# The second layer's eight units become four over the first half of time and four over the second half

## The chip, the cores and the metric

The kernel runs on all 8 cores of one Trainium2 chip. Cores work alone: core 2b + h computes half h of the 64 frequency columns of batch element b. The metric is the device time in microseconds (us) of the slowest core. The five engines of a core that appear here are TensorE (PE in the profile, with its weight loads as PEld), VectorE (DVE), ScalarE (ACT), GpSimd (POOL) and SyncE (SP), whose queue issues most of the DMAs.

## The reference, cut to what matters

The input x has 4 batches, 32 channels, T = 128 time steps and Q = 64 columns. Two layers of the same kind follow each other; the first ("intra") runs its recurrence along Q, the second ("inter") along T.

```python
def _gla(x, ...):                     # x: sequences, length L, 64 features
    q, k, v = x @ Wq * Dk ** (-0.5), x @ Wk, x @ Wv
    gk = log_sigmoid(x @ Wg1 @ Wg2) / 32.0
    # chunks of 32; a causal product inside the chunk, a state between chunks
    o = o / sqrt(mean(o * o) + EPS) * gn          # per head, 4 heads of 32
    return (o * silu(x @ Wr)) @ Wo
u = ln(x) over channels;  y = deconv1d(_gla(unfold(u along Q))) + x
u = ln(y) over channels;  z = deconv1d(_gla(unfold(u along T))) + y
```

A chunked linear attention with gates is the same as one causal product over the whole sequence: score(t, s) is q(t) times the decay from s to t times k(s), for s <= t. The kernel computes it in that form. Both decays come from running sums of the gate, one that multiplies q and one that multiplies k.

## The kernel before

A core owns 128 time steps of 32 columns. Both layers are cut into 8 units of 512 own tokens. A unit of the first layer covers 16 lines in time and is made of two half-units of 512 tokens each (a window of 32 columns before the own ones is computed too). A unit of the second layer (units 8 to 15, half-units 16 to 23) covers 4 own columns with all 128 time steps, so it needs the first layer's result at every time step. Half-unit 16 can therefore start only after the whole first layer is done.

The steps of one half-unit are: `project_z` (gate) and `project_v` on TensorE; `gate_exp`, `gate_log` on ScalarE with `cap_gate`, `max_gate`, `split_gate_hi` on VectorE between and behind them; `split_gate_lo` on GpSimd; `sum_gate` on TensorE; `decay_exp_q`, `decay_exp_k` and `copy_v` on ScalarE; `project_q`, `project_k` on TensorE; `decay_q`, `decay_k` on VectorE. For a unit there follow `project_r`, `scores1(g, x)` for two pairs of heads (x = 0, 1), each with `mask_scores(g, x)` on VectorE over 128x1024 numbers, `attend1`, `square_o`, `mean_square`, `log_ms`, `factor_log`, `factor`, `out_r`, and at last `gated_out` on GpSimd (or `last_out` on VectorE for the last unit of a layer). All matmuls of scores, attention, squares and heads are in float32 and show as two records each in the trace; the projections are float16 with a high and a low part of the weights.

When groups of units are done (`PIECES`), `head0` or `head1` multiplies by the output weights, and `store` adds bias and residual on VectorE. In the first layer `store(0)` to `store(3)` write Y, and `mean_x`, `center`, `square_x`, `var_x`, `log_x`, `exp_x`, `norm_x`, `split_hi`, `split_lo` for chunks 4 to 7 turn it into the second layer's input U1. SyncE's `load_group` then moves U1 into the token buffers F (4 of them). In the second layer `head1(5)` to `head1(8)` handle units 12, 13, 14, 15 one by one, and their `store` is four instructions on 32 partitions each.

What sets the order is written out by hand: each engine has one long list of calls, which it runs strictly in that order, with semaphore waits at the head of each call. `keep_clock(count, bank)` is defined before but not called; it issues float32 matmuls of 128x128 by 128 columns whose result is thrown away.

Inside a scores call of the second layer (line 900) each matmul has a stationary operand of 32 rows and 128 columns (32 features, 128 keys) and streams 128 queries; the two heads of a pair lie in two different groups of 32 rows.

Of the kernel before, what the change touches and what calls it, by code (L numbers as in the profile page):

```python
# [16 lines left out]
ALU = mybir.AluOpType  # L17
# [28 lines left out]
CHUNKS1 = (((0, 1, 2, 3), (0, QL)), ((4, 5), (0, QL)), ((6, 7), (0, QL // 2)), ((6, 7), (QL // 2, QL)))  # L46
LN0, LN1 = 4, len(CHUNKS1)
LNW = (TL // LN0 * POS,) * LN0 + tuple(len(c) * (TL // 2) * (q1 - q0) for c, (q0, q1) in CHUNKS1)
TAIL = len(PIECES[0]) * T // G0
# [10 lines left out]
CONST_COLS = (P, 2 * OWN, P, P)  # L60
# [3 lines left out]
def constants(half):  # L64

    out = []
    s, t = np.meshgrid(np.arange(P), np.arange(P), indexing="ij")
    scale = (DH ** -0.5) / UW ** 2
    for seq in (WIN, T):
        same = (s // seq) == (t // seq)  # L70
        mid = (t // seq) * seq + seq // 2 - 1
        after = same & (s > mid) & (s <= t)
        before = same & (s <= mid) & (s > t)
        out.append((before.astype(np.float64) - after) / GATE_DIV)
        if seq == WIN:
            key, window = s[:, :2 * OWN] % WIN, s[:, :2 * OWN] // WIN
            query, of_window = OWN + t[:, :2 * OWN] % OWN, t[:, :2 * OWN] // OWN
            first = OWN if half == 0 else 1
            out.append(((window == of_window) & (key <= query) & (key >= first)) * scale)
        else:  # L80
            out.append((same & (s <= t)) * scale)
    return np.concatenate(out, axis=1).astype(np.float32)
# [10 lines left out]
def units_with(kh):  # L93

    return kh + 1 if kh < KH0 else 2 * (group_of(kh) + 1)
# [6 lines left out]
def build(nc, x, xres, const, layers, out):  # L102
    ctx = ExitStack()
    with ctx:  # L104
# [6 lines left out]
        def ring(name, count, shape, dt=F32):  # L111
# [6 lines left out]
        Z = sb("Z", [P, QL * T])  # L118
        CONST = sb("CONST", [P, CONST_AT[-1]])
        ones32 = sb("ones32", [P, P])  # L120
        tri = ring("tri", 2, [P, P], F16)
        mask0 = CONST[:, CONST_AT[1]:CONST_AT[2]]
        mask1 = CONST[:, CONST_AT[3]:CONST_AT[4]]
# [13 lines left out]
        U1 = [sb(f"U1{a}", [P, QL * T + 2], F16) for a in ("hi", "lo")]  # L137
# [11 lines left out]
        Qbd = ring("Qbd", 2, [P, H, S])  # L149
        AT = [ring(f"AT{m}", 2, [P, 2 * S]) for m in range(2)]  # L150
# [20 lines left out]
        wg_done, head_done, wraw_ready, whi_ready, w_ready, gb_ready, e_ready, tri_ready = (  # L171
            [sem(f"{k}{n}") for n in range(2)] for k in
            ("wg_done", "head_done", "wraw_ready", "whi_ready", "w_ready", "gb_ready", "e_ready", "tri_ready"))
# [17 lines left out]
        last_og_ready = sem("last_og_ready")  # L191
# [15 lines left out]
        def own_columns(c, t):  # L207

            groups, (q0, q1) = CHUNKS1[c - LN0]
# [886 lines left out]
```

## Time and profile before

| what | value |
|---|---|
| time, median of 3 runs | 187.54 us (186.83 to 187.98) |
| profiled execution, its own time | 186.25 us |
| its span, slowest core | 184.5 us (cores: 181.6 to 184.5) |
| mean granted TensorE clock of the cores | 0.950 to 0.974 |
| busy: PE / DVE / ACT / POOL | 158.7 / 151.4 / 134.2 / 50.5 us |
| first layer, roughly | 15 to 105 us of the span |
| between the layers | 105 to 119.7 us |
| second layer's units | 119.7 to 180 us |

A busy share is the time in which at least one instruction of that engine is in flight. Matmuls are pipelined: a record's duration contains a fixed latency, so the distance from one call's start to the next call's start is the better price of a call than its length. On ScalarE and VectorE too the start of one instruction lies a little before the recorded end of the one before it.

### The profile page before, as it was taken

The numbers are of one execution on the slowest core, as the hardware profiler recorded it, in microseconds if no ns is written. First come the engines' busy times: TensorE is split into PE (matmuls) and PEld (weight loads), VectorE is DVE, ScalarE is ACT, GpSimd is POOL, SyncE is SP. The second block draws the span as 40 slices with busy tenths as digits, with TensorE's granted clock in tenths as the row PEclk, the third lists the DMA queues.
The fourth block names the chain that finished last, engine by engine and source line by source line (L and its number), as shares of the span: only waits on it lengthen the run. The fifth ranks groups of instructions, "written<-read, shape, count | busy, mean of one in ns | idle before, by whom it ended". The sixth has DMA issues, their size and how long they took to land. (4 is left out here: it accounts for less than half of the span.)

```text
span 184.5 us, 5873 instructions; the slowest of 8 cores (181.6 to 184.5 us)
## 1 busy us (share of the span) xinstructions
PE 158.7 (86%) x2264; PEld 112.0 (61%) x2264; DVE 151.4 (82%) x272; ACT 134.2 (73%) x257; POOL 50.5 (27%) x49
## 2 busy tenths in 40 slices
PE   1986989999779799999999828799999999999940
PEld 1655767777457668774775427576676666656620
DVE  1379799999958889998698954799989898777995
ACT  2289799998939499896669574879877766864750
POOL 7500042222405253445102200222052326112220
PEclk9998899999999999999999975999999999999995
DMA  5911413332153144300110011100010000001011
GB/s 131 236 66 34 79 28 65 72 54 36 46 89 68 46 64 125 91 21 11 50 32 4 2 21 52 32 16 24 22 32 21 7 4 0 5 5 57 0 31 29
DMA packets 21596, 8.34 MB, mean 45 GB/s; under 512 B 17280, under 2 KB 20448, under 8 KB 21568
## 3 DMA queue, kind: packets, MB, share of 16 engines
q1 hardware_dynamic: 20976, 7.27, 17.5%
q0 software_dynamic: 176, 0.35, 0.8%
q10 hardware_dynamic: 416, 0.35, 0.8%
q8 instruction: 18, 0.29, 0.7%
q14 instruction: 10, 0.08, 0.2%
HBM read 2.52 MB, written 0.52 MB: 16 GB/s over the span
## 5 line engine op out<-in xcount | busy, mean ns | idle before, releaser
L345 POOL TENSOR_TENSOR gate_lo<-gate,gate_hi 128x512 f16<-128x512 f32 x22 | 26.6, 1210 | 83.7 <-DVE gate_hi L607 83.7
L353 POOL TENSOR_TENSOR og<-o_r,fac 128x512 f32<-128x512 f32 x14 | 17.9, 1278 | 42.6 <-ACT fac L481 19.7
L649 DVE TENSOR_TENSOR AT<-pAO,CONST 128x1024 f32<-128x1024 f32 x16 | 19.5, 1220 | 3.6 <-PE pAO L900 3.3
L402 ACT ACTIVATE gexp<-pGV 128x512 f32<-128x512 f32 x24 | 14.5, 603 | 9.4 <-PE pGV L806 9.2
L805 PE MATMUL pGV<-Whi,F 128*128 128x128 f16 x96 | 14.4, 230 | 8.0 <-DVE F L563 4.7
L600 DVE SCALAR_TENSOR_TENSOR gate<-pGV,gln 128x512 f32<-128x512 f32 x24 | 16.5, 687 | 4.1 <-ACT gln L414 3.9
L900 PE MATMUL pAO<-QI,ki 32*128 32x128 f32 x256 | 18.6, 282 | 0.9 <-DVE AT L649 0.7
L643 DVE TENSOR_TENSOR AT<-pAO,CONST 128x1024 f32<-128x1024 f32 x16 | 19.3, 1217 | 0.0
L866 PE MATMUL pAO<-Qbd,ki 128*64 128x128 f32 x256 | 16.8, 278 | 2.7 <-DMA Qbd<-QI 2.6
L900 PEld LDWEIGHTS pAO<-QI,ki 32*128 32x128 f32 x256 | 15.6, 186 | 5.7 <-issue 3.9
L635 DVE TENSOR_TENSOR ki<-pQK,ek 128x512 f32<-128x512 f32 x24 | 16.4, 685 | 2.1 <-ACT ek L431 1.6
L805 PEld LDWEIGHTS pGV<-Whi,F 128*128 128x128 f16 x96 | 9.7, 102 | 13.1 <-issue 9.5
L414 ACT ACTIVATE gln<-gcap 128x512 f32<-128x512 f32 x24 | 15.2, 632 | 2.3 <-DVE gcap L593 2.2
L866 PEld LDWEIGHTS pAO<-Qbd,ki 128*64 128x64 f32 x256 | 13.7, 136 | 5.0 <-DMA Qbd<-QI 4.0
L821 PE MATMUL pQK<-F,Whi 128*128 128x512 f16 (+1 forms) x48 | 16.7, 351 | 0.0
L822 PE MATMUL pQK<-F,Wlo 128*128 128x512 f16 (+1 forms) x48 | 16.6, 349 | 0.0
L425 ACT ACTIVATE eq<-pC 128x256 f32<-128x256 f32 (+1 forms) x24 | 10.8, 450 | 6.8 <-PE pC L853 6.8
L593 DVE TENSOR_SCALAR gcap<-gexp 128x512 f32<-128x512 f32 x24 | 10.2, 427 | 5.9 <-ACT gexp L402 5.7
L815 PE MATMUL pGV<-Whi,F 128*128 128x128 f16 x96 | 14.1, 227 | 0.9 <-ACT v L408 0.9
L806 PE MATMUL pGV<-Wlo,F 128*128 128x128 f16 x96 | 14.5, 231 | 0.0
L408 ACT ACTIVATE v<-pGV 128x512 f32<-128x512 f32 x24 | 14.4, 599 | 0.0
L431 ACT ACTIVATE ek<-pC 128x512 f32<-128x512 f32 x24 | 14.3, 594 | 0.0
(135 smaller groups left out, 395.1 us busy)
## 6 DMA issues: line engine op xcount, KB each, us to landing
Qbd<-QI SPq DMA_DIRECT2D x64, 32.0 KB, 1.9
X<-in_x SPq DMA_DIRECT2D x4, 260.0 KB, 6.0
F<-U0hi SPq DMA_DIRECT2D x14, 64.0 KB, 2.4
F<-U0lo SPq DMA_DIRECT2D x14, 64.0 KB, 2.5
XRES<-in_xres SPq DMA_DIRECT2D x1, 512.0 KB, 4.3
F<-U1hi SPq DMA_DIRECT2D x14, 32.0 KB, 1.9
F<-U1lo SPq DMA_DIRECT2D x14, 32.0 KB, 1.9
Wraw<-in_proj ACTq DMA_DIRECT2D x1, 256.0 KB, 7.4
```

The source lines that it names most:

```text
L345: nc.gpsimd.tensor_tensor(gate_lo[kh % 2][:], gate[kh % 2][:], gate_hi[kh % 2][:], ALU.subtract).then_inc(gate_lo_ready, 1)
L353: nc.gpsimd.tensor_tensor(og[:, g % PG, :], o_r[g % 2][:], fac[:], ALU.mult).then_inc(og_ready, 1)
L414: nc.scalar.activation(gln[kh % 2][:], gcap[kh % 2][:], ACT.Ln, bias=1.0).then_inc(gln_ready, 1)
L600: nc.vector.scalar_tensor_tensor(gate[kh % 2][:], pGV[:, 0], -1.0 / UW, gln[kh % 2][:], ALU.mult, ALU.max).then_inc(gate_ready, 1)
L635: nc.vector.tensor_tensor(ki[kh % NK][:], pK, ek[kh % 2][:], ALU.mult).then_inc(ki_ready, 1)
L643: nc.vector.tensor_tensor(to[:].rearrange("p (a w q) -> p a w q", w=2, q=OWN), pA[:, x, :].rearrange("p (a q) -> p a q", q=OWN).unsqueeze( ...
L649: nc.vector.tensor_tensor(to[:].rearrange("p (a t) -> p a t", t=P), pA.rearrange("p x (j t) -> p (x j) t", t=P), mask1.unsqueeze(1).broadc ...
L805: nc.tensor.matmul(pGV[:, 0, j], tok, Whi[n][:, 0, :], start=True, stop=False)
L821: nc.tensor.matmul(to, Whi[n][:, m, :], moving, start=True, stop=False)
L822: return nc.tensor.matmul(to, Wlo[n][:, m, :], moving, start=False, stop=True)
L866: a = nc.tensor.matmul(pA[w * WIN:(w + 1) * WIN, x, j * H * OWN:(j + 1) * H * OWN], ki[kh % NK][:, line * WIN:(line + 1) * WIN], Qbd[g % 2 ...
L900: a = nc.tensor.matmul(pA[:, i, t], ki[kh % NK][r, t], QI[g % 2][r, t], start=True, stop=True)
```

## The change

Nothing of the arithmetic's meaning changes. The second layer is cut another way:

- Four **early** units (8 to 11, half-units 16 to 19): unit b covers the 8 own columns of channel block b at time steps 0 to 63. They need only chunk 4 of the normalized Y, the first half of time. Four **late** units (12 to 15, half-units 20 to 23): time steps 64 to 127 of the same columns, with the keys and values of both halves. The first half's keys and values are kept (KI1, in the space of X and Qbd, and v).
- `scores_early(g)`: 32 matmuls with a stationary operand of 32 rows by 64 columns and 64 queries, then one `mask_scores` instead of two. `scores_late(g, x)`: 16 matmuls per call with a stationary operand of 32 rows by 128 columns and 64 queries, where `scores1` had 8 with 128 queries. `attend_early` and `attend_late`: 32 matmuls with 64 queries instead of 16 with 128. The early forms wait in the middle for TensorE's own first half (`first_heads`, `first_lines`).
- `copy_v` of the second layer becomes two instructions of 64 partitions each. `keep_edges` and `copy_shared` are new, small, on ScalarE.
- Late outputs: `residual_late` adds Y by 8 matmuls into the output bank, `head_late` follows with 4 small and 8 larger ones, and `store` is one instruction 128x130 instead of four of 32x128.
- XRES is loaded from GpSimd's queue instead of SyncE's. The constants grow from 448 to 672 columns.
- All five lists are written anew, also for the first layer, and `keep_clock` is called 21 times: 9 matmuls near the start and 12 between the layers.

```diff
-CHUNKS1 = (((0, 1, 2, 3), (0, QL)), ((4, 5), (0, QL)), ((6, 7), (0, QL // 2)), ((6, 7), (QL // 2, QL)))
+CHUNKS1 = ((0, 1, 2, 3), (4, 5), (6,), (7,))
+HALF = T // 2
+NA = G1 // 2
+OUT_A, OUT_B = QL * (HALF - 1), 2 * (HALF + 1)
...
             def copy_v(kh):
                 act.wait_ge(v_done, kh + 1)
+                if kh >= KH0:
...
+                    for w in range(2):
+                        rows = slice(w * HALF, w * HALF + HALF)
+                        to = v[2 * b + (w ^ late)][rows]
+                        nc.scalar.activation(to[:, ::-1, :] if late else to, pGV[rows, 1], ACT.Copy, scale=1.0 / UW).then_inc(v_ready, 1)
+                    return
...
-                    for j in range(TILES):
-                        r = slice(sg * S + j * T, sg * S + (j + 1) * T)
-                        last = nc.vector.scalar_tensor_tensor(Z[rows, r], pOut[p][C * j:C * j + C, 0:T], cols[1][rows, 2:3],
-                                                              Y[rows, r], ALU.add, ALU.add)
...
+                    last = nc.vector.tensor_scalar(ZB[:, p - HEADS0 - 1, :], pOut[p][:, 0:OUT_B], cols[1][:, 2:3], None, ALU.add)
...
+                pe.wait_ge(at_ready, masks_before(g, 0))
+                for x in range(2):
+                    if x == 1:
+                        pe.wait_ge(first_heads, kh - KH0 + 1)
+                    for q in range(QL):
+                        w = q % 2
+                        for i in range(2):
+                            r = slice(DH * (2 * x + i), DH * (2 * x + i + 1))
+                            at = (x * TILES + q // 2) * HALF
+                            a = nc.tensor.matmul(pA[w * HALF:(w + 1) * HALF, i, at:at + HALF],
+                                                 keys[r, q, w * HALF:(w + 1) * HALF], QI[kh % 2][r, q * HALF:(q + 1) * HALF],
+                                                 start=True, stop=True)
+                    a.then_inc(a_done if x == 1 else first_heads, 1)
+
+            def scores_late(g, x):
...
                 for j in range(TILES):
-                    t = slice(j * P, (j + 1) * P)
-                    for i in range(2):
-                        r = slice(DH * (2 * x + i), DH * (2 * x + i + 1))
-                        a = nc.tensor.matmul(pA[:, i, t], ki[kh % NK][r, t], QI[g % 2][r, t], start=True, stop=True)
+                    for w in range(2):
+                        for i in range(2):
+                            r, at = slice(DH * (2 * x + i), DH * (2 * x + i + 1)), (2 * j + w) * HALF
+                            a = nc.tensor.matmul(pA[:, i, at:at + HALF], keys[r, TILES - 1 - j, 1 - w], QI[kh % 2][r, at:at + HALF],
+                                                 start=True, stop=True)
                 a.then_inc(a_done, 1)
...
+            def residual_late(p):
+
+                b = p - HEADS0 - 1
+                for j in range(TILES):
+                    for w in range(2):
+                        q = QL - 1 - 2 * j - w
+                        line = Y[C * b:C * b + C, q * T + HALF - 1:(q + 1) * T]
+                        nc.tensor.matmul(pOut[p][C * j:C * j + C, w * (HALF + 1):(w + 1) * (HALF + 1)], unit32[C * b:C * b + C, :],
+                                         line, start=w == 0, stop=False, skip_group_check=True)
```

The lists move work at three places. First TensorE at the end of the first layer. Before, both halves of the last attention (line 885) and all heads (line 940) come ahead of the first projection of the second layer (lines 805, 806).

```order
L885 MATMUL pAO<-AT,v 32x64 x32
L940 MATMUL pGV<-og,E 32x256 x4
...
L923 MATMUL pC<-osq,ones 128x512
L773 MATMUL pQK<-Y,ones 128x256
L940 MATMUL pQK<-og,E 32x128 x4
...
L773 MATMUL pQK<-xsq,ones 128x256
L773 MATMUL pGV<-Y,ones 128x128
L773 MATMUL pAO<-Y,ones 128x128
L773 MATMUL pGV<-xsq,ones 128x128
L805 MATMUL pGV<-Whi,F 128x128
```

In the changed kernel the last attention is line 944, heads are line 1044, `keep_clock` is line 828, `mean_x` and `var_x` are line 832, and the first projection is line 864.

```order
L832 MATMUL pQK<-xsq,ones 128x256
L828 MATMUL pAO<-ones 128x128
L832 MATMUL pGV<-Y,ones 128x128
L828 MATMUL pAO<-ones 128x128
L944 MATMUL pAO<-AT,v 32x64 x16
L832 MATMUL pGV<-xsq,ones 128x128
L944 MATMUL pAO<-AT,v 32x64 x16
L864 MATMUL pGV<-Whi,F 128x128
```

The last unit's mean square, the last head and the mean and variance of the last chunk of Y now stand behind the first projections of half-unit 16, with `keep_clock` between them; of the chunks, three of four are still ahead.

The second place is the end of TensorE's list: before, units 14 and 15 with scores (line 900), attention (line 914) and heads (line 953).

```order
L900 MATMUL pAO<-QI,ki 128x128 x8
L914 MATMUL pAO<-AT,v 32x128 x16
L953 MATMUL pGV<-og,E 32x127 x8
L900 MATMUL pAO<-QI,ki 128x128 x8
L923 MATMUL pQK<-osq,ones 128x512
L914 MATMUL pAO<-AT,v 32x128 x16
```

And in the changed kernel (line 980 `scores_late`, 1018 `attend_late`, 1064 `residual_late`, 1077 and 1082 `head_late`):

```order
L980 MATMUL pAO<-QI,Qbd 128x64 x16
L1064 MATMUL pGV<-Y,CONST 32x65 x8
L1018 MATMUL pAO<-AT,v 32x64 x32
L980 MATMUL pAO<-QI,Qbd 128x64 x16
L1064 MATMUL pGV<-Y,CONST 32x65 x8
L1027 MATMUL pQK<-osq,ones 128x512
L1018 MATMUL pAO<-AT,v 32x64 x32
L1077 MATMUL pGV<-ogE,E 32x2 x4
L1082 MATMUL pGV<-og,E 32x2x64 x8
```

Each scores call has twice the matmuls with half the queries and the same stationary shape, and the residual's matmuls come between.

The third place is the end of VectorE's list, before (line 704 is `store`):

```order
L704 SCALAR_TENSOR_TENSOR Z<-pGV,cols,Y 32x128 x4
L678 TENSOR_TENSOR o_silu<-o_r,rln 128x512
L685 TENSOR_TENSOR og<-o_silu,fac_ln 128x512
L704 SCALAR_TENSOR_TENSOR Z<-pGV,cols,Y 32x128 x4
L704 SCALAR_TENSOR_TENSOR Z<-pQK,cols,Y 32x128 x4
```

and in the changed kernel:

```order
L741 TENSOR_TENSOR o_silu<-o_r,rln 128x512
L770 TENSOR_SCALAR ZB<-pGV,cols 128x130
L750 TENSOR_TENSOR og<-o_silu,fac_ln 128x512
L770 TENSOR_SCALAR ZB<-pGV,cols 128x130
L770 TENSOR_SCALAR ZB<-pQK,cols 128x130
```

Each store is one instruction, and the one for unit 13 stands behind `o_silu` instead of ahead of it.

## Rows read from the trace of the kernel before

**Rows 1.** The page: the span and the granted clock in 40 slices.
```profile
span 184.5 us, 5873 instructions; the slowest of 8 cores (181.6 to 184.5 us)
PEclk9998899999999999999999975999999999999995
```

**Rows 2.** Stretches: length, busy us (instructions) of PE, PEld, DVE, ACT, POOL; clock.
```profile
105.00:119.70 14.70, 10.03 (x90) 7.39 (x81) 8.75 (x21) 9.34 (x22) 1.16 (x1) 0.77 0.14 33
119.70:176.90 57.20, 54.62 (x748) 36.75 (x746) 50.05 (x78) 41.90 (x79) 15.39 (x13) 1.00 0.06 17
```

**Rows 3.** PE's timeline between the layers: start us, us, line, tiles, records.
```profile
95.51 1.97 PE L866 MATMUL pAO<-Qbd,ki 128*64 128x128 f32 x32
97.41 1.12 PE L923 MATMUL pC<-osq,ones 128*128 128x512 f32 x2
98.46 1.26 PE L885 MATMUL pAO<-AT,v 128*32 128x64 f32 x64
99.55 1.57 PE L940 MATMUL pGV<-og,E 128*32 128x256 f32 x24
...
102.51 0.70 PE L773 MATMUL pQK<-Y,ones 128*128 128x256 f32 x2 [0.34 <-DVE Y L695]
103.14 0.90 PE L940 MATMUL pQK<-og,E 128*32 128x128 f32 x24
...
107.01 0.49 PE L773 MATMUL pGV<-xsq,ones 128*128 128x128 f32 x2 [0.50 <-ACT xsq L372]
110.26 0.27 PE L805 MATMUL pGV<-Whi,F 128*128 128x128 f16 x1 [2.76 <-DVE F L563]
...
119.70 1.16 PE L900 MATMUL pAO<-QI,ki 32*128 32x128 f32 x16
```

**Rows 4.** PE's timeline: calls of attention and scores in the second layer.
```profile
124.81 1.08 PE L914 MATMUL pAO<-AT,v 128*32 128x128 f32 x32
126.01 1.16 PE L900 MATMUL pAO<-QI,ki 32*128 32x128 f32 x16
127.10 0.39 PE L821 MATMUL pC<-F,Whi 128*128 128x512 f16 x1
```

**Rows 5.** PE's timeline: two attention calls of the first layer, 64 queries a matmul.
```profile
93.94 1.10 PE L885 MATMUL pAO<-AT,v 128*32 128x64 f32 x64
94.97 0.28 PE L821 MATMUL pC<-F,Whi 128*128 128x256 f16 x1
```

**Rows 6.** One line's records: duration ns min/median/max (L763 near 15.9 us; L885, L900).
```profile
L763 PEld LDWEIGHTS pAO<-Whead x2: 182/184/186, 15.9 to 16.0; 64*128 64x128 f32 x2
L763 PE MATMUL pAO<-Whead x2: 272/296/320, 15.9 to 16.0; 64*128 64x64 f32 x2
L885 PE MATMUL pAO<-AT,v x64: 219/219/243, 93.9 to 94.8; 128*32 128x64 f32 x64
L900 PEld LDWEIGHTS pAO<-QI,ki x256: 181/187/187, 119.7 to 172.1; 32*128 32x128 f32 x128
```

**Rows 7.** PEld's timeline: both weight loads of L763, from first start to last end.
```profile
15.88 0.29 PEld L763 LDWEIGHTS pAO<-Whead 64*128 64x128 f32 x2
```

**Rows 8.** Groups of instructions by line: busy us, mean ns.
```profile
L649 DVE TENSOR_TENSOR AT<-pAO,CONST 128x1024 f32<-128x1024 f32 x16 | 19.5, 1220 | 3.6 <-PE pAO L900 3.3
L408 ACT ACTIVATE v<-pGV 128x512 f32<-128x512 f32 x24 | 14.4, 599 | 0.0
```

**Rows 9.** Timelines of ACT and DVE at the end.
```profile
177.66 0.63 ACT L481 ACTIVATE fac_ln<-msln 128x512 f32<-128x512 f32 x1
176.54 1.43 DVE L704 SCALAR_TENSOR_TENSOR Z<-pGV,cols,Y 32x128 f32<-32x128 f32 x4
178.00 0.69 DVE L678 TENSOR_TENSOR o_silu<-o_r,rln 128x512 f32<-128x512 f32 x1
178.78 0.69 DVE L685 TENSOR_TENSOR og<-o_silu,fac_ln 128x512 f32<-128x512 f32 x1
180.97 1.45 DVE L704 SCALAR_TENSOR_TENSOR Z<-pQK,cols,Y 32x128 f32<-32x128 f32 x4
```

More of the change, by code:

```diff
@@ L68, in constants @@
     scale = (DH ** -0.5) / UW ** 2
[L69 to L81, printed above, removed]
+    same = s // WIN == t // WIN
+    mid = (t // WIN) * WIN + WIN // 2 - 1
+    after = same & (s > mid) & (s <= t)
+    before = same & (s <= mid) & (s > t)
+    out.append((before.astype(np.float64) - after) / GATE_DIV)
+    key, window = s[:, :2 * OWN] % WIN, s[:, :2 * OWN] // WIN
+    query, of_window = OWN + t[:, :2 * OWN] % OWN, t[:, :2 * OWN] // OWN
+    first = OWN if half == 0 else 1
+    out.append(((window == of_window) & (key <= query) & (key >= first)) * scale)
+    same = s // HALF == t // HALF
+    out.append((same & (s > t)).astype(np.float64) / GATE_DIV)
+    out.append(-(same & (s <= t)).astype(np.float64) / GATE_DIV)
+    key, query = s % HALF, t % HALF
+    out.append(((key <= query) & (key > 0))[:, :HALF] * scale)
+    out.append(np.where(s // HALF == t // HALF, key <= query, key > 0) * scale)
+    out.append((s[:, :C] % C == t[:, :C]).astype(np.float64))
     return np.concatenate(out, axis=1).astype(np.float32)
@@ new lines, in scores_late, with attend_early @@
+                a.then_inc(a_done, 1)
+            def attend_early(g):
+                kh, b = halves_of(g)[0], g - G0
+                m = masks_before(g, 0)
+                pe.wait_ge(at_ready, m + 1)
+                pe.wait_ge(v_ready, KH0 + 2 * (b + 1))
+                if ends_layer(g - 1):
+                    pe.wait_ge(o_r_ready, g)
+                else:
+                    pe.wait_ge(msln_ready, g)
+                for w in range(2):
+                    if w == 1:
+                        pe.wait_ge(first_lines, b + 1)
+                    for j in range(TILES):
+                        for h in range(H):
+                            r, q = slice(DH * h, DH * h + DH), (2 * j + w) * HALF
+                            a0 = (h % 2 * 2 * TILES + h // 2 * TILES + j) * HALF
+                            o = nc.tensor.matmul(pO[r, q:q + HALF], v[2 * b + w][w * HALF:(w + 1) * HALF, j, r],
+                                                 AT[m // 2 % 2][m % 2][w * HALF:(w + 1) * HALF, a0:a0 + HALF], start=True, stop=True)
+                    o.then_inc(att_done if w == 1 else first_lines, 1)
@@ new lines, in head_late @@
+            def head_late(p):
+                b = p - HEADS0 - 1
+                if last_of_layer(PIECES[p][-1]):
+                    pe.wait_ge(last_og_ready, 2)
+                else:
+                    pe.wait_ge(og_ready, logs_before(PIECES[p][-1]) + 1)
+                pe.wait_ge(edge_ready, 1)
+                for j in range(TILES):
+                    o = pOut[p][C * j:C * j + C, 0:OUT_B].rearrange("p (q t) -> p q t", q=2)
+                    nc.tensor.matmul(o[:, :, 0], E[1][:, 1, :], ogE[:, b, 2 * j:2 * j + 2], start=False, stop=False, skip_group_check=True)
+                for k in range(KS):
+                    for j in range(TILES):
+                        o = pOut[p][C * j:C * j + C, 0:OUT_B].rearrange("p (q t) -> p q t", q=2)
+                        seqs = og[:, b, :].rearrange("p (q t) -> p q t", q=QL)[:, 2 * j:2 * j + 2, :]
+                        last = nc.tensor.matmul(o[:, :, k:k + HALF], E[1][:, k, :], seqs, start=False, stop=k == KS - 1, skip_group_check=True)
@@ L1089 @@
            for k, a in in_maps[0].items()}
[L1090 removed]
+    out = nc.dram_tensor("out", (P, OUT_A + NA * OUT_B), F32, kind="ExternalOutput").ap()
     layers = [{k: aps[f"in_{k}{n}"] for k in W_NAMES} for n in range(2)]
```

503 lines of the change are left out of this document (284 added, 219 removed).

## The prediction

> **What bounds the kernel now.** I read the page first: a span of 184.5 us, and a granted TensorE clock that is full except in a few slices: the first ones, the last, and slices 23 and 24 (counted from 0, 4.6 us each, so 106 to 115 us), where the digits are 7 and 5, which is the lower level of 1.2 GHz for some 7 us [rows 1]. The stretches say what lies there: between 105.0 and 119.7 us PE is busy 10.03 of 14.70 us at a mean clock of 0.77 and VectorE 8.75, so nobody is full [rows 2]. In the timeline of that stretch the last scores call of the first layer starts at 96.5 (half of the row of two calls at 95.51), PE then has heads and statistics of Y, idles 2.76 us ahead of 110.26, where the first projection of the second layer starts, and reaches the second layer's first scores at 119.70 [rows 3]. This is latency: each unit of the second layer needs every time step of the first.
>
> From 119.7 to 176.9 us PE is busy 54.62 of 57.20 us, VectorE 50.05, ScalarE 41.90 [rows 2]. So in the second layer TensorE is the nearest to a bound, with 2.6 us of idle time, and what I add to it counts nearly in full.
>
> The profiled execution took 186.25 us, 1.75 over its span; the median of the runs is 187.54, which is 1.29 above that. I sum changes against the span and apply the same difference to the median.
>
> **The change part by part.**
>
> *Start and first layer.* Same work in a new order, `norm_x(1)` behind the first half-unit's copies, 9 kept-clock matmuls. I take -0.8 us, about one 128x512 VectorE instruction taken out ahead of the first projection (the o_silu row has 0.69 [rows 9]). Bounds: -2.0 and +1.0, since I can't price a rewritten order of 85 us, and the constants' load, half as large again, goes ahead of two loads of x.
>
> *Between the layers.* In the new list, behind the first half of the last scores call, PE has a mean square (1.12), a head (1.57), the other half of the scores (0.98), a mean (0.70), a head (0.90), a variance (0.70), mean and variance of a smaller chunk (0.49 each), the last attention in two halves (1.26) and five kept-clock matmuls (priced like 0.25 each, from the 0.49 of the two-record group of that size at 107.01): 9.4 us [rows 3]. Neighbours overlap by about 0.1 us each, so 8.4. From 96.5 that is 104.9 for the first projection, less 0.8 from the start: 104.1, instead of 110.26. One step of norm and one `split_lo` now stand ahead of the last masks on VectorE, which costs about 0.7 of that: 104.9. From there to the first scores it takes 9.44 us now [rows 3], of which gate sum, exp, cap, log, max and the hand-offs are a chain; at full clock the 8 projection records (spaced 0.11 at the low clock, 0.055 at the full one) save 0.4. So first scores at 113.9 instead of 119.70: -5.8 in all, of which -0.8 was counted, hence **-5.0**. Bounds: -8 (chain filled better) and -1 (see the third rival). What is late next is the chunks of the late half; their mean, variance and splits (mean 0.49, variance 0.49) move behind the first scores or beside them: counted below.
>
> *Scores, late.* A call now lasts 1.09 us from start to the next call (126.01 to 127.10) for 16 records, 8 in each of two row groups [rows 4], so 0.112 us per record of a group, with a fill of 0.2. In the late form a call has 32 records, 16 in each group, that stream half as long but load the same 128 columns. Does the load or the stream set the pace? The two records of line 763 tell: 64x128 stationary, 64 columns streamed. The first and second load last 182 and 186 ns and together 0.29 us, so the second starts 0.10 to 0.11 us after the first [rows 6, 7], while 64 streamed columns of float32 need 56 ns or so in a stream (line 885: 64 records in four groups in 1.03 us, 0.064 each of a group with its fill [rows 5]). And the second matmul there lasts 272 ns where one behind a 32-column load lasts 219 [rows 6]: 53 ns of waiting for weights. So the load sets the pace: 16 x 0.107 + 0.2 = 1.91 us a call, +0.82 over 1.09; eight calls, **+6.6**. Bounds: +0 (streams set the pace) and +13 (loads and streams of a row group don't overlap: 16 x (0.107 + 0.053) + 0.2 = 2.76).
>
> The page "TensorE: Matmul & The Clock Gate" of the Trainium skill (section "Part 3: Packing small matmuls") says that a weight load overlaps matmuls in flight only when the row group differs. By that rule the upper bound would be the price, and the forecast 6.8 us later. The trace disagrees: a scores call of 8 loads and 8 streams of 0.107 in each row group would last over 1.7 us, and lasts 1.09 [rows 4].
>
> *Scores, early.* 32 matmuls of 32x64, four at a time: 16 records a group of 0.056, 0.9 us, plus two fills of 0.2 and one wait for TensorE's own result. That wait has no row; from below it is nothing, from above the 219 ns of a whole record [rows 6]; I take 0.2. 1.5 instead of 2 x 1.09: -0.68, four units, **-2.7**. Bounds: -3.5, -1.5.
>
> *Attention.* Early: 32 matmuls of 64 queries, two runs of 16 (0.515 each by line 885 [rows 5]) plus a fill and the same kind of wait: 1.45 instead of about 1.0 [rows 4]: **+1.8** for four. Late: the same streamed columns, 0.
>
> *Heads and residual.* Per late unit 8 + 4 small matmuls more, about 0.45 us by the spacing of line 885; two of four units lie ahead of the end, with a mean or variance now behind the first scores (0.5): **+1.4**. Sum on TensorE in the second layer: 6.6 - 2.7 + 1.8 + 1.4 = **+7.1**.
>
> *VectorE and ScalarE in the second layer.* Four masks of 1.22 us go, -4.9; ScalarE gets four times two more `copy_v` pieces, 8 x 0.60 = +4.8 [rows 8]. Both lie beside TensorE's work: 45 and 47 us against 64. I give **-0.8** for a third of TensorE's 2.6 us of idle time. If that cover is gone (VectorE the true bound), -4.9 replaces +7.1 in part, the second rival. The XRES load on GpSimd's queue and F loads in 128-byte pieces cost nothing: GpSimd is busy 15.39 of 57.20 [rows 2], and four token buffers run ahead.
>
> *The end.* `store` of unit 13 (1.43) stands ahead of `o_silu` now; the factor is ready at 178.29 and `og` starts at 178.78 [rows 9]: -0.4. Behind `og` (179.47) the span has 5.0 us: a head (about 0.9 with hand-offs), four stores of a late unit's 0.36 after the other unit's four, and the output's DMA, 2.1 from 182.43. With one store of about 0.25 it is 0.05 + 0.9 + 0.25 + 2.1 = 3.3: -1.7. Together **-2.1**.
>
> **Sum:** -0.8 - 5.0 + 7.1 - 0.8 - 2.1 = **-1.6 us**: span 182.9, profiled execution 184.6, median 185.9. A measurement of this kernel can tell about 1% from no change, so 185.66 and 189.42 are the edges of "same".
>
> **Rivals.**
>
> 1. *The loads are hidden or cheaper.* If the two row groups or the reorder of loads make the late call 1.09 to 1.3 us, the sum loses 5 to 6.6: 179.3 to 181. For it: in the row of line 900 loads of 187 ns come every 0.07 [rows 4, 6], so loads do overlap each other. Against: the wait of 53 ns in line 763. 16%.
>
> 2. *VectorE bounds the second layer.* It is busy 50.05 of 57.20 [rows 2], and the masks stand in a chain with the scores. Then the four masks and short stores count (-4.9 and more) and half of the +7.1 hides: 187.54 - 0.8 - 5.0 - 4.9 + 3.5 - 2.1 = 178.2; with less of it 181. Against: PE's 95%. 12%.
>
> 3. *The hole between the layers stays, slower than before.* PE's list puts mean, head and variance ahead of the last attention, and each waits for the one before over VectorE, ScalarE and GpSimd (head 2 for the gated output, mean 6 for its store). If each of five hand-offs costs 0.8 us more than I took, the first projection starts at 109, the gain is 1, and the sum is +2.4: 189.9; if the clock falls there too, its 7 us at half speed cost 2 more. It decides from a first projection later than about 107. 20%.
>
> 4. *Loads and streams serial in a row group* (the upper bound of a late call): +6.8 on the sum, 192.7. 3%.
>
> **Numbers.** My own case gets 49%, with a spread of about 1.5 us around 185.9, so half same, most of the rest faster. Faster than 185.66: 0.22 of my case, 0.16 and 0.11 of the first two rivals, together 0.49; slower than 189.42: 0.18 of the third, 0.03 of the fourth, 0.01 of mine, 0.22; same 0.29. The range takes in the first two rivals and the near half of the third: 178.5 to 190.0.
>
> **What would show it.** In the changed kernel's profile: the first second-layer projection at 103 to 106 us of the span and no slice of low clock there; a `scores_late` call of 1.8 to 2.0 us of 32 records and a `scores_early` call near 1.5 of 64; PE over 93% busy from the first scores to the last mean square, VectorE near 75%; the last `og` to the end of the span in 3.3 us. A late call of 1.1 us, a first projection after 107, or VectorE fuller than PE in the second layer would make the forecast wrong.

## The result, and the profile after

The changed kernel takes 190.43 us (median of 19 runs), the kernel before 187.15 in the same comparison. The ratio is **1.0075** [1.0048, 1.0101]: slower by 0.75%, 1.4 us, where 1.6 us less was forecast. The ratio lies inside the 1% that the prediction took for "same", and the seven runs behind it (187.3 to 189.7) inside its range, whose end the median of all runs is just above; but the likeliest case had the other sign. The ratio rests on the seven quickest of the 19 runs and leaves out not only the four (194.5 to 195.8) in which cores ran at a mean clock of 0.92 to 0.93, as cores 2 and 3 did in the profile below, but also eight (189.9 to 191.8) with no core below 0.94, so that 1.4 us is rather the least that the change costs: with these eight the median is 189.9, 2.8 us above the kernel before.

The changed kernel's cores agree less with each other. In those seven runs the mean of the eight spans is 184.1 us and the slowest core, which sets the time, takes 186.8, 2.7 more. The kernel before, as it was run again beside the experiments, has a mean of 183.1 to 183.5 and a slowest core of 184.5 to 185.4, 1.4 to 1.9 more. The spans of the profiled run (cores 2 and 3 are not read):

```profile
core 0: 185.4 us, clock 0.976
core 1: 186.3 us, clock 0.962
...
core 4: 186.7 us, clock 0.960
core 5: 190.0 us, clock 0.952
core 6: 188.0 us, clock 0.963
core 7: 182.9 us, clock 0.971
```

Core 7 took the 182.9 us of the forecast; core 5 took 7 more. Begin with core 7. Its page's clock:

```profile
PEclk9999699999999999999999999999999579999999
```

And three stretches (length, busy us and instructions of PE, PEld, DVE, ACT, POOL, clock):

```profile
104.70:114.00 9.30, 9.02 (x118) 7.35 (x114) 8.06 (x17) 9.15 (x19) 1.16 (x1) 1.00 0.22 38
114.00:177.20 63.20, 61.64 (x1298) 44.44 (x1299) 47.00 (x76) 47.48 (x92) 15.52 (x13) 0.95 0.08 16
141.60:148.20 6.60, 6.60 (x45) 4.90 (x43) 4.09 (x7) 3.01 (x6) 1.49 (x2) 0.50 0.01 2
```

Between the layers the clock is full now, where [rows 2] had 0.77. But the late part, all at full clock before [rows 1, 2], has 6.6 us at 0.50, the level of 1.2 GHz. TensorE's timeline of this core, places that answer to [rows 3, 4]:

```profile
104.66 0.23 PE L864 MATMUL pGV<-Whi,F 128*128 128x128 f16 x1
...
114.04 1.48 PE L963 MATMUL pAO<-QI,X 32*64 32x64 f32 x64
...
137.30 2.00 PE L980 MATMUL pAO<-QI,X 32*128 32x64 f32 x32
139.23 1.39 PE L1000 MATMUL pAO<-AT,v 64*32 64x64 f32 x64
140.62 2.89 PE L980 MATMUL pAO<-QI,X 32*128 32x64 f32 x32
143.44 0.29 PE L911 MATMUL pC<-tri,gate_hi 128*128 128x128 f16 x1
```

The first projection of the second layer starts at 104.66 (110.26 before), its first scores at 114.04. A late score call lasts 1.93 us (137.30 to 139.23); the next one, at 140.62, runs into the low clock and takes 2.82. Core 1 has its first stretch of low clock before any late score call, of which the first starts at 142.44:

```profile
138.20:141.40 3.20, 3.20 (x19) 2.18 (x17) 3.16 (x5) 1.25 (x3) 1.53 (x1) 0.50 0.07 13
```

```profile
142.44 2.00 PE L980 MATMUL pAO<-QI,X 32*128 32x64 f32 x32
```

Core 5, in the first layer:

```profile
67.69 1.10 PE L944 MATMUL pAO<-AT,v 128*32 128x64 f32 x64
71.77 1.09 PE L925 MATMUL pAO<-Qbd,ki 128*64 128x128 f32 x16 [2.98 <-DMA Qbd<-QI]
75.81 1.97 PE L925 MATMUL pAO<-Qbd,ki 128*64 128x128 f32 x16 [2.94 <-DMA Qbd<-QI]
77.71 0.29 PE L911 MATMUL pC<-tri,gate_hi 128*128 128x128 f16 x1
```

Two score calls wait 3 us each for their spread queries, a DMA; behind them the records last 0.29 instead of 0.22 us and the call 1.97 instead of 1.09, since the clock has fallen at 73. SyncE's queue in front of those waits shows why (start, us from the first issue to the end of the last, count):

```profile
58.82 1.64 SPq L336 DMA_DIRECT2D Qbd<-QI x1
60.49 1.29 SPq L326 DMA_DIRECT2D F<-U0hi x2
61.84 1.28 SPq L326 DMA_DIRECT2D F<-U0lo x2
63.23 13.32 SPq L336 DMA_DIRECT2D Qbd<-QI x15
```

The tokens of unit 7 (`load_group(7)`) now stand ahead of `spread_q(8)`; before they stood behind it. The queue is issuing without a pause from 58.8 to 76.5, and the issues of `Qbd` take 0.89 us each on this core.

The path of a typical core, medians over the cores of each profiled run, without cores 2 and 3 of the changed kernel's (us of the span; "late part" is the first scores of the second layer to the end of the last mean square; e1, the changed kernel but for one load, stands in for it where all eight cores are to be read). Each row is one execution:

| | first L2 projection | late part | cores with low clock between 120 and 160 us | ratio to before |
|---|---|---|---|---|
| before | 109.7 | 57.0 | 0 of 8 | |
| changed | 108.1 | 63.3 | 6 of 6 | 1.0075 |
| e1 XRES load back | 106.1 | 63.1 | 8 of 8 | 1.0094 |
| e2 before, calls split | 108.3 | 62.9 | 1 of 8 | 1.033 |
| e3 no kept clock | 106.8 | 65.7 | 8 of 8 | 1.0267 |
| e4 half the keys | 106.4 | 54.5 | 0 of 8 | 0.9692 |
| e5 keys halved | 106.7 | 56.4 | 1 of 8 | 0.9718 |
| e6 queue order | 104.6 | 62.4 | 7 of 8 | 1.0045 |
| e7 kept clock added | 106.0 | 65.4 | 8 of 8 | 1.0183 |
| e8 e5 and e6 | 104.0 | 56.2 | 4 of 8 | **0.9699** |
| e9 e6, calls apart | 105.2 | 61.8 | 5 of 8 | |
| e10 e8, calls apart | 104.7 | 56.1 | 0 of 8 | 0.9682 |
| e11 e8, filled | 104.8 | 63.0 | 4 of 8 | 1.0016 |
| e12 e2, filled | 108.6 | 69.9 | 0 of 8 | 1.0707 |

### The profile page after: what moved, and what is told of

It reads as the page before. It is cut to its first block, busy times and chain, and to the rows that moved or that the text cites. A ratio compares the mean times of both kernels' runs of the same rounds, so it can differ in the third digit from the quotient of the medians.

```text
span 194.0 us, 7171 instructions; the slowest of 8 cores (182.9 to 194.0 us)
## 1 busy us (share of the span) xinstructions
PE 177.7 (92%) x2914; PEld 131.1 (68%) x2914; DVE 145.9 (75%) x257; ACT 138.6 (71%) x267; POOL 51.5 (27%) x49
## 4 chain that ended last, share of the span: by engine, by line
PE 50%; SPq 16%; ACT 11%; issue 8%; DMA 7%; DVE 6%; ACTq 0%; DVEq 0%
PE pAO L980 11%; SPq L336 9%; SPq L326 7%; PE pAO L1027 4%; DMA Qbd<-QI 3%; PE pAO L1018 3%; PE pAO L925 3%; PE pAO L1000 2%; PE pQK L880 2%; DMA F<-UL 2%; PE pQK L1027 2%; DMA X<-in_x 2%; PE pAO L833 2%; PE pAO L944 2%; PE pQK L881 2%
## 5 line engine op out<-in xcount | busy, mean ns | idle before, releaser
L384 POOL TENSOR_TENSOR og<-o_r,fac 128x512 f32<-128x512 f32 x14 | 18.6, 1329 | 48.7 <-ACT fac L521 38.7
L712 DVE TENSOR_TENSOR AT<-pAO,CONST 128x1024 f32<-128x1024 f32 x12 | 14.7, 1221 | 11.0 <-PE pAO L980 11.0
L705 DVE TENSOR_TENSOR AT<-pAO,CONST 128x1024 f32<-128x1024 f32 x16 | 19.5, 1219 | 1.4 <-PE pAO L925 1.4
L502 ACT ACTIVATE osq<-pAO 128x512 f32<-128x512 f32 x16 | 9.6, 600 | 11.6 <-PE pAO L1018 8.2
L465 ACT ACTIVATE eq<-pC 128x256 f32<-128x256 f32 (+1 forms) x24 | 10.9, 454 | 9.1 <-PE pC L912 8.9
L454 ACT ACTIVATE gln<-gcap 128x512 f32<-128x512 f32 x24 | 15.2, 635 | 2.5 <-DVE gcap L644 2.5
L864 PE MATMUL pGV<-Whi,F 128*128 128x128 f16 x96 | 13.3, 219 | 3.5 <-DVE F L614 2.4
L679 DVE TENSOR_TENSOR QI<-pQK,eq 128x256 f32<-128x256 f32 (+1 forms) x24 | 12.1, 506 | 3.5 <-ACT eq L465 3.0
L911 PE MATMUL pC<-tri,gate_hi 128*128 128x128 f16 x96 | 14.1, 227 | 0.5 <-DVE gate_lo L665 0.5
L912 PE MATMUL pC<-tri,gate_lo 128*128 128x128 f16 x96 | 14.2, 227 | 0.0
L864 PEld LDWEIGHTS pGV<-Whi,F 128*128 128x128 f16 x96 | 9.1, 97 | 7.2 <-issue 2.6
L727 DVE TENSOR_TENSOR o_r<-pAO,r_raw 128x512 f32<-128x512 f32 x16 | 11.0, 687 | 3.9 <-ACT osq L502 3.7
L1027 PE MATMUL pAO<-osq,ones 128*128 128x512 f32 x24 | 13.7, 656 | 0.1
L874 PE MATMUL pGV<-Whi,F 128*128 128x128 f16 x96 | 13.6, 222 | 0.0
```

The costliest lines, as they stand in the source:

```text
L384: nc.gpsimd.tensor_tensor(og[:, g % PG, :], o_r[g % 2][:], fac[:], ALU.mult).then_inc(og_ready, 1)
L454: nc.scalar.activation(gln[kh % 2][:], gcap[kh % 2][:], ACT.Ln, bias=1.0).then_inc(gln_ready, 1)
L705: nc.vector.tensor_tensor(to[:].rearrange("p (a w q) -> p a w q", w=2, q=OWN), pA[:, x, :].rearrange("p (a q) -> p a q", q=OWN).unsqueeze( ...
L864: nc.tensor.matmul(pGV[:, 0, j], tok, Whi[n][:, 0, :], start=True, stop=False)
L1027: nc.tensor.matmul(p_ms(g), ones32[:], osq[:], start=True, stop=True).then_inc(ms_done, 1)
```

## The experiments

### First layer: which edit made the queries late

**e1.** The XRES load is on SyncE's queue behind `spread_q(9)` again, as in the kernel before.

> The changed kernel with the XRES load back on SyncE's queue, behind spread_q(9), as in the kernel before. Theory A (the load from GpSimd's queue lands together with the moves of Q in some cores and delays them; PE idles twice near 68 to 76 us and its clock falls at 73 in half of the cores): the slowest core gets 2 to 4 us shorter, no low clock near 73 us, time 185 to 187. Rival (the moves are late because SyncE's queue itself has the token load of unit 7 ahead of them; XRES is not to blame): the waits near 70 us stay or grow, as XRES now takes 0.6 us more of that queue, time within 1 us of the changed kernel's 188.6 (its undisturbed runs).

Measured 188.85 us, 1.0094 [1.0053, 1.0135]: as the changed kernel. The waits for queries between 55 and 95 us stay at 2.6 us a core in the median (before: 1.2; changed: 3.1 over its six cores). One core has a low clock near 73 us, where the changed kernel had four. The ratio shows no gain, so the moved residual load is not what costs the time; whether it adds to the waits, one profile can't tell.

**e6.** The tokens of unit 7 behind both spreads, one spread further back than the kernel before had them (there `load_group(7)` stood between `spread_q(8)` and `spread_q(9)`):

```diff
-            load_group(5); load_group(6); spread_q(6); spread_q(7); load_group(7); spread_q(8); spread_q(9); spread_q(10)
+            load_group(5); load_group(6); spread_q(6); spread_q(7); spread_q(8); spread_q(9); load_group(7); spread_q(10)
```

> The changed kernel with the tokens of unit 7 loaded behind the spreading of units 8 and 9 on SyncE's queue instead of ahead of it. Theory A (the order on this queue makes TensorE wait for the spread queries near 70 us of the span, on some cores up to 6 us in all, and the clock falls to its low level behind the longest of these waits, near 73): the waits for the queries fall to 1 to 2 us in all on every core, no low clock near 73, the slowest core ends 1 to 3 us earlier, 186 to 188 us. Rival B (the tokens of unit 7 come late in their place, or the waits are of single transfers that take long whatever stands ahead of them): waits remain, 188 to 190 us.

On core 5 of this run, the same queue:

```profile
58.28 8.24 SPq L336 DMA_DIRECT2D Qbd<-QI x9
66.56 1.29 SPq L326 DMA_DIRECT2D F<-U0hi x2
67.90 1.29 SPq L326 DMA_DIRECT2D F<-U0lo x2
69.30 6.51 SPq L336 DMA_DIRECT2D Qbd<-QI x8
```

The waits fall to 1.3 us in the median and 2.0 at most (they were up to 6.3), no core has a low clock near 73, and the first projection of the second layer comes at 104.6 in the median, 103.0 to 106.1 over the cores, where the changed kernel had 104.7 to 111.5. The other rows of the table agree: with this queue order (e6, e8 to e11) the medians are 104.0 to 105.2, and in the six without it (changed, e1, e3, e4, e5, e7) 106.0 to 108.1. On the path theory A holds, though a low clock of 3.4 us near 78 us remains on five of the 32 cores of e8 to e11. In the time little of it arrives: 188.97 us, 1.0045 [1.0002, 1.0088] against 1.0075, intervals that overlap; the mean of the cores is 183.3 against 184.1, the slowest 186.1 against 186.8. The slowest core is now one of the three with the longest low clock in the late part.

### Late score calls: what a record costs

**e2.** The kernel before, with the score matmuls of its last four units cut in two along the queries, as the changed kernel has them; same result.

```diff
+                    parts = 2 if g >= G0 + 4 else 1
+                    for w in range(parts):
+                        u = slice(j * P + w * P // parts, j * P + (w + 1) * P // parts)
...
-                            a = nc.tensor.matmul(pA[:, i, t], ki[kh % NK][r, t], QI[g % 2][r, t], start=True, stop=True)
+                                a = nc.tensor.matmul(pA[:, i, u], ki[kh % NK][r, t], QI[g % 2][r, u], start=True, stop=True)
```

> The kernel before, with each score matmul of its last four units (line 900) written as two of 64 queries with the same 128 keys; the result is the same. If the loads of 128 columns set the pace (theory A), a call grows from 1.09 to about 1.93 us, eight calls, +6.7 us if TensorE bounds this stretch, and more if the granted clock falls in it: 193 to 197. If streams set the pace and the change's late form was dear for another reason: a call stays near 1.1 to 1.2 us and the time within 1 us of 187.2.

```profile
148.78 2.00 PE L903 MATMUL pAO<-QI,ki 32*128 32x64 f32 x32 [0.37 <-DVE AT L649]
150.71 0.54 PE L917 MATMUL pAO<-AT,v 128*32 128x128 f32 x12
```

1.93 us from call to next, 1.09 before [rows 4]; 192.71 us, 1.033 [1.0271, 1.0389]. The same columns stream, and records and loads are twice as many; by the ratio the eight calls cost 6.2 us. Whether it is the loads or the number of records, e4 and e5 separate.

**e4.** The changed kernel, whose late scores load only the first 64 of each 128 keys (the scores of the others are left out).

> The changed kernel with scores_late loading only the first 64 of its 128 keys (the scores of the other 64 keys are left out). Theory A (loads set the pace of late scores, and with it TensorE the pace of the late units): a call falls from 1.93 to 1.0 to 1.1 us, eight calls, -5 to -7 us, and the low clock near 142 us goes, another 3 us less: 179 to 182. Rival (another engine or the chain of masks bounds the late units): calls shorten, the time falls by 2 us or less. Rival on the clock: it falls near 142 whatever the load is.

```profile
138.71 1.15 PE L980 MATMUL pAO<-QI,X 32*64 32x64 f32 x32
139.79 1.39 PE L1000 MATMUL pAO<-AT,v 64*32 64x64 f32 x64
```

1.08 us a call, ratio 0.9692 [0.9598, 0.9785]. The late part falls by 8.6 us against e1's; the calls account for 6.8 (8 x 0.85), and no core has a low clock there any more, which is the likely rest. The ratio rests on two runs (179.85 and 181.95).

**e5.** All keys, in two stationary halves whose outputs go to different partitions; same result.

```diff
-                            a = nc.tensor.matmul(pA[:, i, at:at + HALF], keys[r, TILES - 1 - j, 1 - w], ...
+                            for b in range(2):
+                                s = slice(b * HALF, (b + 1) * HALF)
+                                a = nc.tensor.matmul(pA[s, i, at:at + HALF], keys[r, TILES - 1 - j, 1 - w, s], ...
```

> The changed kernel with each score matmul of the late units cut into two stationary halves of 64 keys, each writing 64 of the 128 output partitions; same result, 64 instead of 32 records a call, each loading half the columns. Run with half the keys left out, a late call lasted 1.08 us instead of 1.93. Theory A (a record's pace is its load of 128 columns, and loads to different parts of the array run beside each other): the call falls to 1.0 to 1.3 us, eight calls give 5 to 7 us, the low-clock stretch near 142 us of the span may go with them, so 180 to 183 us. Rival B (the engine's queue issues records one after another and their number sets the pace, so halves cost as much as wholes): the call stays at 1.8 us or more and the time at 188 to 191. Rival C: the call shortens but VectorE's masks then bound the second layer, 183 to 186.

**e8.** e5 and e6 together.

> Both edits together: the late score matmuls cut into two halves of 64 keys, and the tokens of unit 7 loaded behind the spreading of units 8 and 9. If both theories A hold, 178 to 182 us, below the kernel before (187.2) as well as the changed one; if only the cut works, 180 to 183; if neither does, 188 or more.

e5 takes 181.87 us (0.9718 [0.9658, 0.9779]), e8 181.83 (0.9699 [0.9648, 0.9751]; mean of the cores 176.3): faster than the kernel before by 3%. From e8's fastest core:

```profile
135.31 1.16 PE L982 MATMUL pAO<-QI,X 32*64 32x64 f32 x64
136.40 1.39 PE L1002 MATMUL pAO<-AT,v 64*32 64x64 f32 x64
```

and its late part as a stretch:

```profile
112.10:166.80 54.70, 52.02 (x1553) 35.40 (x1555) 47.86 (x76) 46.92 (x92) 15.72 (x13) 1.00 0.09 19
```

64 records, the same keys and queries, in 1.09 us instead of 1.93. So the number of records isn't the price (rival B falls); the columns loaded one after another into one part of the array are. VectorE is at 47.86 of 54.70: it doesn't bound yet (rival C).

### The clock in the late part

In e6's profiled run cores differ in little else. First scores to last mean square: 59.8 us on core 1, which has no low clock; 61.3 to 63.1 on the four with one of 3.4 us; 62.9 to 64.8 on the three with 6.8. So 6.8 us of it cost some 3.9, of which half speed accounts for 3.4; only one core is without. The stretch of core 1 for [rows 2] to stand against:

```profile
112.40:172.20 59.80, 58.32 (x1289) 42.06 (x1292) 47.74 (x76) 47.14 (x92) 15.61 (x13) 1.00 0.08 16
```

**e3.** Without any kept-clock matmul.

> The changed kernel with no keep_clock matmul at all (21 fewer). If they hold the clock between the layers, the clock falls there for 3.4 to 6.8 us as in the kernel before, first projection of the second layer 0 to 1 us earlier, first scores 1 to 3 us later, time +1 to +3. Rival: they only take TensorE's time, the chain of gates sets the pace, time the same or 1 us less.

191.82 us, 1.0267 [1.0195, 1.0339]. Core 0, the page's clock and then the stretch between the layers:

```profile
PEclk9998599999999999999999999997599579999998
```

```profile
107.00:116.40 9.40, 7.59 (x109) 5.27 (x102) 8.13 (x17) 9.25 (x19) 1.16 (x1) 1.00 0.22 38
```

The clock between the layers is full without them, with TensorE busy 7.59 of 9.40 us, and falls twice later. The kept-clock matmuls that I counted in that stretch aren't what holds it there; they matter for what comes 10 to 40 us later, in a way that I can't read from the traces. On six of the eight cores the first fall comes at 125.0 to 133.1 us, some 10 us or more before that core's first late score call (140.1 to 143.6): the late calls can't be its cause.

**e7.** Two kept-clock matmuls ahead of each score call of unit 12 (128 columns each, 0.23 us apart; the text on record says 512, which is wrong).

```diff
+                if g == G0 + NA:
+                    keep_clock(2, pA[:, 0])
```

> The changed kernel with two kept-clock matmuls of 512 columns ahead of each of the two score calls of unit 12, where the granted clock falls for 6.8 us near 142 us of the span on nearly every core. They cost about 0.4 us each call, 0.8 in all. Theory A (the clock falls for what TensorE does in the calls just before, many short records behind long loads, and denser columns there hold it): the low stretch goes, worth about 3.2 us, net -2.4 us, 186 to 187. Rival B (four such matmuls don't change it, or the low stretch only moves): +0.8 us, 189 to 190.

1.0183 [1.0103, 1.0264], from two runs (189.1 and 191.2): some 2 us above the changed kernel, of which the added matmuls are 0.9, and more than theory B's +0.8. Low stretches between 120 and 160 us sum to 3.4 to 10.2 us a core, 65 us over the eight, where e1 has 51. Dense columns ahead of the long calls don't hold the clock.

**e9, e10.** The second score call of unit 12 is moved behind `project_v(21)`, on top of e6 and on top of e8.

```diff
-scores_late(12, 0); attend_early(11); scores_late(12, 1)
-            sum_gate(21, 12); project_k(21); mean_square(11); project_v(21); project_z(23); ...
+scores_late(12, 0); attend_early(11)
+            sum_gate(21, 12); project_k(21); mean_square(11); project_v(21); scores_late(12, 1); project_z(23); ...
```

> The changed kernel with unit 7's tokens loaded behind the spreading of units 8 and 9 (as in the run before) and, new here, the two score calls of unit 12 taken apart: a gate sum, two projections and a mean square (about 2.3 us) now stand between the early attention of unit 11 and the second call. Nothing is added or left out. In the run with the first edit alone the clock was low for 3.4 or 6.8 us from 141 to 145 us on seven of eight cores. Theory A (the clock falls because two calls paced by their loads follow each other with only 1.4 us between them; in the kernel before with halved score calls such calls stood further apart, and it didn't fall): the low stretch goes on most cores, -1.5 to -3 us against the run with the first edit alone (188.97), 186 to 187.5. Rival B (a single such call is enough, or another part of the second layer makes it fall): low stretches stay on six or more cores, perhaps moved by some us, 188 to 190.

> The version with halved keys in the late score calls and the moved load of unit 7's tokens, with the two score calls of unit 12 taken apart as well. There the clock fell on four of eight cores between 133 and 140 us, for 3.4 or 6.8 us. Theory A: no low stretch there, 180 to 181 us instead of 181.8. Rival B: as it was, 181.5 to 182.5, or 0.5 us more because the second score call, its mask and the attention of unit 12 come later.

e9: five cores with 3.4 us each, 17 us in all where e6 had 34; three cores have none there. All five falls begin before the moved call starts (138.5 to 143.2 against 142.4 to 147.4 us), so two such calls close together are not needed. It has no ratio (its runs spread from 184.56 to 205.99), and in time it is inconclusive. e10: no low stretch between 120 and 160 us where e8 had four (one core has 3.4 us at 167), but 181.51 us, 0.9682 [0.9644, 0.972], as e8: the late part is 56.1, while e8's cores without low clock had 54.7 to 55.6, so the moved call costs about 1 us. That it holds the clock is not shown: on three of e8's four cores the fall (133.5 to 137.3) comes before that core's first late call, which e10 doesn't touch.

**e11, e12.** Is it that TensorE has no pauses any more? Kept-clock matmuls fill the pauses: four ahead of each late call of e8 (calls as long as the changed kernel's, but dense), two ahead of each second-layer score call of e2.

> The version with halved keys and moved load (181.8 us), with four kept-clock matmuls (128 columns each, 0.23 us apart) ahead of each of the eight late score calls, so that a call with them lasts the 2.0 us that the load-bound call of the changed kernel lasts, but is filled with dense columns; same result. It asks what makes the clock fall near 142 us of the span. Theory A (the slow loads: calls in which few columns stream): no low stretch in the second layer, the eight calls cost 0.9 us each, 187 to 188.5 us, sum of the second layer's scores to the last mean square near 61 us. Theory B (the engine is without a pause from 114 us on, whatever it streams; the kernel with halved keys had pauses of 1.9 us in that stretch and the changed one 0.9): the clock falls for 3.4 to 10 us between 135 and 150 us on most cores, 189.5 to 193 us.

> The kernel before with the score calls of its last four units halved along their queries (192.7 us; calls of 1.93 us as in the changed kernel, no low stretch in the second layer on seven of eight cores, TensorE busy 96%), with two kept-clock matmuls ahead of each of the sixteen score calls of the second layer, 0.45 us a call, which takes nearly all of the engine's pauses; same result. Theory A (slow loads make the clock fall): no more low stretches than without them, and up to 5 to 7 us for the matmuls, 197 to 200 us. Theory B (an engine without pauses makes it fall): low stretches of 3.4 to 10 us between 125 and 165 us on most cores, 200 to 205 us.

e11 186.81 us, 1.0016 [0.9981, 1.0051], low for 3.4 us on four cores, as many as e8, and on all four before the first late call (falls at 133.3 to 135.3, calls from 138.9 on): theory A's time and less, though not its "no low stretch". e12 199.74 us, 1.0707 [1.0659, 1.0754], core 2, the page's clock and the late part:

```profile
PEclk9997999999999999999999699999999999999995
```

```profile
118.00:188.00 70.00, 68.83 (x935) 51.92 (x934) 50.16 (x78) 41.90 (x78) 15.38 (x13) 1.00 0.05 14
```

Busy 98% and at full clock on all eight cores: a TensorE without pauses doesn't by itself make it fall. Theory B is out. Nor do long load-paced calls alone (e2 on one core of eight, e12 on none).

One profile for each kernel is thin, so here is an estimate from every run: a core's time at low clock is about 2 x (1 - its mean clock) x its span, the start and the end of the span included. Means over all cores, of the 4 to 15 runs of each kernel with no core below 0.93:

| kernel | us at low clock, a core |
|---|---|
| changed / e1 / e6 | 11.0 / 10.9 / 9.5 |
| e3 no kept clock / e7 kept clock added | 15.2 / 12.9 |
| e9 (e6, calls apart) | 5.3 |
| e5 / e8, short late calls | 5.5 / 4.8 |
| e10 (e8, calls apart) / e11 (e8, filled) | 4.3 / 4.4 |

So short late calls, or long ones taken apart, spare 4 to 6 us of low clock a core; taking short calls apart or filling them does little. But the long calls only make it more frequent: with the *early* units ahead the clock falls on some cores before any late call (one core of the changed kernel, one each of e5 and e7, three of e8, four of e11, six of e3), and without those units it stays up behind long calls (e2, but for one core, and e12). Every kernel whose clock falls in the late part on more than one core has the early units in the 25 us before. What in them does it isn't settled: no kernel changes the shape of the early units alone, they came with a new order of all lists, and e7 fits no reading I have.

## Why the prediction was wrong, step by step

It summed one core's path. On core 7 that sum came out (182.9), but by luck: several steps missed and cancelled. The steps that failed are the first layer, where the moved loads were put at nothing and cost a median core 1.5 us; the late part, where the fall of the clock (+3 to +4 us) stood in no term and the work was priced 3.7 us too high; and the slowest of eight cores, which stood in no term either.

- **Start and first layer, -0.8, bounds -2 to +1: failed.** "I can't price a rewritten order of 85 us" and "nothing" for the moved loads left out one thing that could be seen in the change: on SyncE's queue `load_group(7)` moved past `spread_q(8)`. Against e6 it costs a median core 1.5 us (106.1 in e1, 104.6 in e6), and the worst one of the changed kernel about 5 (6.3 us of waits, and the low clock at 73). The first scores of the layer did come earlier, by 0.4 (e1) to 1.4 us (e6).
- **Between the layers, -5.0: the first projection was right once the queue is mended.** Forecast 104.9; core 7 104.7, median of e6 104.6 (the sum counted five kept-clock matmuls ahead of it; there are four, 0.25 us less). The chain from there to the first scores, priced 0.4 shorter, was not: 9.4 us on core 7 at full clock, 9.44 before at the low one. Before, ScalarE was half idle in it:

```profile
110.26:119.70 9.44, 8.02 (x73) 6.24 (x73) 5.58 (x11) 5.66 (x13) 1.16 (x1) 0.71 0.17 44
```

Now ScalarE is busy 9.15 of 9.30 us: the last unit's square and factors, `split_hi` of the last chunks and a second piece of each `copy_v` stand there too, which is the likely reason that the full clock gave nothing. The forecast had no term for ScalarE here.
- **Late calls, +6.6: right.** 1.91 forecast, 1.93 measured; +6.2 by e2. By the rule of the page "TensorE: Matmul & The Clock Gate" of the Trainium skill (section "Part 3: Packing small matmuls"), that a weight load overlaps matmuls in flight only when the row group differs, the estimate was 2.76 us; e2's and the changed kernel's calls of 1.93 us disagree.
- **Early calls, -2.7: right.** 1.41 to 1.48 us against 1.5, first one 1.6; -2.8. **Early attention, +1.8: too dear,** 1.32 to 1.40 us: +1.2 for the four.
- **Heads, residual, means, +1.4, and idle time, -0.8: both mis-sized.** On e6's core 1 (no low clock) TensorE is busy 58.32 us, 3.7 more than [rows 2], not 7.1; and it is idle 1.48 instead of 2.58. The time from each call's start to the next call's start shows where: scores +3.6, attention +1.1, heads and residual together only +0.1, and means, variances, gate sums and projections 2.2 less, most of which is waiting that is gone. So the late part should have grown by 2.6, not 6.3.
- **The clock in the late part: not in the sum at all.** About +3 to +4 on a typical core. What makes it fall stays open; it comes with the early units and more often with long late calls behind them. By accident it fills the gap that the over-priced term left: 63.2 us on core 7, 63.5 forecast. I had read "full clock from 119.7" of [rows 2] as a property of the stage and not of the instructions that ran in it. The "what would show it" list named the clock between the layers alone.
- **The end, -2.1: nearly right.** Last mean square to the end 7.6 before, 5.7 on core 7: -1.9; the last `og` starts at 178.59 and ends 3.6 us before the end, 3.3 forecast.
- **The slowest of eight: not in the sum.** Before, the low clock came in the same place on all cores, and in the profiled run they ended within 2.9 us. Now waits and low clock differ by core, and the time is set by the unlucky one: the slowest core stands 2.7 us above the mean instead of 1.4 to 1.9, so 0.8 to 1.3 us of the 1.4.

For a median core (e1's profile; medians, which don't add exactly): first projection -3.6 instead of -5.4, the chain +0.2 instead of -0.4, the late part +6.1 where +6.3 was forecast, the end -1.7 instead of -2.1; the span 184.8 against 183.4, +1.4.

Of the rivals, none was it. The third had the right sign and nearly the right condition (first projection after 107, which holds for four of the six cores read), but not for its reason: there is no hole between the layers, the lateness comes from the first layer. The first (loads cheap) was wrong for this form and became true with halved keys.

## What to carry over

When a change rewrites the order of a DMA queue, write down for each transfer what it has been moved past, even where the change speaks of another part of the kernel; a queue that issues without pause for 18 us, as here, passes each such move on. Where fewer columns stream than are loaded, ask whether the load sets the pace: here it did (1.93 us a call), and cutting the stationary block so that the halves go to different output partitions made the call 1.8 times shorter. And where a kernel is timed by its slowest core, price the spread: a wait that hits every core alike costs its length, one that differs from core to core costs the longest of eight.

## What the runs showed of the hardware

- Score matmuls of 32x64 against a 32x128 stationary block: 1.93 us for 32 records in two row groups, 1.08 with 64 of the columns loaded, and 1.09 for all of them as 64 records in two row groups and two column halves.
- The granted clock fell to 1.2 GHz for 3.4 to 10.2 us with TensorE busy 26.29 of the 27.50 us ahead of it (core 7 of the changed kernel, 114.0 to 141.5), 96%, and stayed at 2.4 GHz with it busy 98% (e12) and 81% (e3, between the layers). How busy the engine is doesn't tell; with dense matmuls added ahead of two long calls the low stretches were longer, not shorter (e7, 65 us over eight cores between 120 and 160 us, e1 51).
- DMA issues of `Qbd` on SyncE's queue took from 0.51 to 2.43 us each between 63 and 77 us of the span, on core 5 of the changed kernel.
